# Moving four of the twelve shift instructions of a softmax group from ScalarE to VectorE

**Trace summary.** The page is one execution under the profiler, slowest core; times in us unless marked ns, Lnnn a source line. Parts: engine busy times, 40 slices in busy tenths (PEclk is TensorE's granted clock), DMA queues, the critical chain, the costliest instruction groups (busy, mean ns, idle before and its releaser), DMA issues.

```text
span 589.1 us, 7825 instructions; the slowest of 8 cores (581.7 to 589.1 us)
## 1 busy us (share of the span) xinstructions
PE 426.6 (72%) x2460; PEld 282.6 (48%) x2460; DVE 446.6 (76%) x726; ACT 394.9 (67%) x764; POOL 185.8 (32%) x189
## 2 busy tenths in 40 slices
PE   1349243438431779999759899986889995879996
PEld 1124111114220446666436566754667774657775
DVE  5745998897998688998977989899699836443442
ACT  1038565768552879999647999984788874536662
POOL 1270793957575340305040303244030404000000
PEclk9985555555655679999879899997989998889999
DMA  4610631111200052211000332210034350044210
GB/s 133 135 42 2 200 104 56 54 54 55 92 1 0 0 104 67 59 44 42 13 1 15 94 89 53 55 42 0 3 88 109 65 83 1 3 95 127 77 46 20
DMA packets 24693, 34.22 MB, mean 58 GB/s; under 512 B 5770, under 2 KB 22090, under 8 KB 24522
## 3 DMA queue, kind: packets, MB, share of 16 engines
q1 hardware_dynamic: 23596, 33.46, 22.3%
q10 hardware_dynamic: 1056, 0.26, 0.2%
HBM read 32.42 MB, written 1.28 MB: 57 GB/s over the span
## 4 chain that ended last, share of the span: by engine, by line
DVE 35%; PE 35%; ACT 14%; issue 9%; DMA 4%; POOL 1%; SPq 0%; ACTq 0%; DVEq 0%
PE bank L614 17%; PE bank L643 10%; DVE ee L1153 4%; DVE rsum L1155 4%; DVE q L1010 4%; DVE pat L1173 3%; DVE pf L1010 2%; ACT ai L797 2%; DVE th L1010 2%; ACT ee L811 2%; ACT pt L833 2%; ACT ai L825 2%; ACT lring L782 2%; ACT ee L805 1%; DVE xq L1010 1%
## 5 line engine op out<-in xcount | busy, mean ns | idle before, releaser
L643 PE MATMUL bank<-w,uring 128*128 128x192 f32 x576 | 115.0, 339 | 0.0
L643 PEld LDWEIGHTS bank<-w,uring 128*128 128x128 f32 x576 | 101.7, 200 | 7.5 <-issue 1.9
L927 POOL TENSOR_SCALAR ee<-ee,rs 128x187 f32<-128x187 f32 x96 | 60.0, 643 | 142.1 <-DVE rs L1159 142.0
L614 PE MATMUL bank<-tT,w1h 128*128 128x384 f16 x384 | 99.3, 342 | 3.3 <-ACT ai L825 2.5
L614 PE MATMUL bank<-tT,w1l 128*128 128x384 f16 x384 | 98.0, 338 | 0.0
L1276 DVE SCALAR_TENSOR_TENSOR uring<-lring,uring 128x384 f32<-128x384 f32 x96 | 55.1, 574 | 29.3 <-ACT lring L784 21.3
L782 ACT ACTIVATE lring<-bank,lift 128x384 f32<-128x384 f32 x96 | 55.6, 580 | 26.8 <-PE bank L614 23.4
L614 PE MATMUL bank<-tT,w1hR 128*128 128x384 f16 x192 | 65.2, 339 | 0.0
L704 ACT ACTIVATE uring<-bank 128x384 f32<-128x384 f32 x96 | 46.4, 483 | 24.7 <-PE bank L614 24.7
L784 ACT ACTIVATE lring<-lring,roof 128x384 f32<-128x384 f32 x96 | 59.3, 617 | 3.1
L797 ACT ACTIVATE ai<-ai,nmax 128x187 f16<-128x187 f16 x144 | 51.8, 443 | 4.7 <-DVE nmax L1010 4.7
(11 more groups left out here) (181 smaller groups left out, 811.4 us busy)
## 6 DMA issues: line engine op xcount, KB each, us to landing
lring<-w_rows SPq DMA_DIRECT2D x96, 96.0 KB, 3.4
wring<-w_rows SPq DMA_DIRECT2D x96, 96.0 KB, 3.1
lring<-in_w SPq DMA_DIRECT2D x4, 768.0 KB, 4.8
uring<-in_w SPq DMA_DIRECT2D x4, 768.0 KB, 4.8
w<-in_w SPq DMA_DIRECT2D x1, 2304.0 KB, 10.1
x<-in_x SPq DMA_DIRECT2D x8, 192.0 KB
ee<-in_wqk SPq DMA_DIRECT2D x1, 960.0 KB, 7.7
out<-res SPq DMA_DIRECT2D x8, 96.0 KB
```

Of the source, the lines that this page charges most:

```text
L614: last = mm(ps[:, 0:COLS], w[:, col:col + 128], T[:, j, :], start=n == 0, stop=n == 4)
L643: last = mm(o, slot_cols(u[t3 % RING][:, :], s), w2[:, t3, :], start=False, stop=t3 == TILES - 1, skip_group_check=True)
L927: last = G.tensor_scalar(ee[:, i, :], ee[:, i, :], rs4[:, i:i + 1], 1.0, ALU.mult, ALU.mult)
```

**Starting point.**

- median of 3 runs: 590.9 us
- profiled execution: time, span of its slowest core: 590.87 us, 589.1 us
- VectorE (DVE) busy: 446.6 us, 76%
- TensorE (PE) busy: 426.6 us, 72%
- ScalarE (ACT) busy: 394.9 us, 67%
- GpSimd (POOL) busy: 185.8 us, 32%
- chain that ended last: DVE 35%, PE 35%, ACT 14%, issue 9%, DMA 4%, POOL 1%

**Task.**

```python
def log_int_softmax(x, scale, bits=4):
    x_int = x / scale
    x_int = x_int - jnp.max(x_int, axis=-1, keepdims=True)
    n = 30.0
    x0_int = jnp.floor(-0.6931 / scale)
    x_int = jnp.maximum(x_int, n * x0_int)
    q = jnp.floor(x_int / x0_int)
    r = x_int - x0_int * q
    ...
h = _L0_tok_ref(x, L0_tok_w)
h = h + _L0_attn_ref(_layernorm(h), ...)     # 12 heads of 16, 192 channels
h = h + _L0_ffn_ref(_layernorm(h), ...)      # 16 experts, SwiGLU
```

**Modification.** Units 8 to 11 of each group are shifted by VectorE, with one `tensor_scalar` (add, then max with 0) each, right behind `nmax`; VectorE waits for `nmax` before the first of them. ScalarE keeps units 0 to 7, four a step. A new semaphore tells VectorE's quotient that its own four are done.

```diff
+SHIFT_ACT = 8
...
+        b_sub_dve = Signal("b_sub_dve", 3)
...
                     if t % 8 in SHIFT_STEPS:
                         for b, g in front_at(k, t):
-                            part, n = SHIFT_STEPS.index(t % 8), UNITS // len(SHIFT_STEPS)
+                            part, n = SHIFT_STEPS.index(t % 8), SHIFT_ACT // len(SHIFT_STEPS)
...
                 ts(nmax[:], rmax[:], -1.0, cc(CLAMP), ALU.mult, ALU.subtract).then_inc(sem, 1)
+                ve.wait_ge(*b_front.at(b, f + B_NEG))
+                plain(ve)
+                for i in range(SHIFT_ACT, UNITS):
+                    last = ts(sc16[:, i, :], sc16[:, i, :], nmax[:, i:i + 1], 0.0, ALU.add, ALU.max)
+                last.then_inc(b_sub_dve.sem, 1)
...
                 sem = b_front.sem
+                ve.wait_ge(*b_sub_dve.at(b, g))
                 ve.wait_ge(*b_sub.at(b, g))
```

**Predicted.** VectorE was taken to bound the kernel more than ScalarE. Terms: about +4 us ahead of the expert tiles, +3 and -2 beside them, -1 for smaller pieces, sum +4, so 595 us, 585 to 605 us 8 times in 10.

**Outcome.** Change in run time: +1.0%.

The changed kernel takes 597.9 us (median of four runs, 596.88 to 598.6) against 592.2 us before on the same chip (589.91 to 593.45): a ratio of 1.0104, 95% interval 1.008 to 1.0128, so about 6 us or 1% slower. The profiled execution took 596.88 us, its slowest core 595.1 us.

The account below looks back on a forecast made before the run.

Parts of the forecast that it names:

- 0.4 gained in the first: First group ahead of the expert tiles: ScalarE's shift is on the chain, so it gains 1.4 us less 1.0.
- VectorE bounds the kernel where the change acts: Where the shifts move: VectorE bounds more than ScalarE; chain mostly VectorE before the tiles, later three engines in turn.
- 17 us that it loses: ScalarE, all twelve groups: four shifts fewer a group at 0.36 us each, 1.4 us a group, 17 us.
- The price of 1.0 us a group: VectorE, each group: four operations at 0.2 us and 0.2 for the wait, 1.0 us, 12 us in all.
- all but one of the groups ahead of the tiles: Four or five groups ahead of the tiles: all but the first wait for VectorE, losing 1.0 to 1.5 us each, about +4.
- three groups lose 1.1 us and two gain from ScalarE's relief: Beside the tiles: three groups on VectorE's path lose 1.1 us each, about +3; about two on ScalarE's shift give -2.
- -2 us for two such groups: Beside the tiles, ScalarE's shift on the chain: 1.4 us each off, busy VectorE's added 1.0 takes most back, about -2.
- The strongest way to the other side: Beside the tiles: ScalarE's six shifts delay TensorE; most of nine groups gain 1.4 us, 582 us; faster by over 1%: 0.18.
- the prediction's warning that a group beside GpSimd could cost 3 us: Where GpSimd still scales the group before: VectorE's added operations may take 0.8 us each, making a group cost 3 us.

**Why the prediction was right on the time and wrong on where it came from.**

The prediction was 595 us, +4 us, within 585 to 605; measured were 597.9 us beside 592.2 before, about +6 us. That the total came near is luck: the prediction had +3.6 us in the first five groups, ahead of the expert tiles (0.4 gained in the first, about 4 lost in the others), and 0 in the seven beside them, and with the change in either part alone the kernel lost 0 and 5.8 us. The two errors cancelled.

**The main cause.** Beside the expert tiles VectorE is busy nearly without a gap from the row maximum to the end of the quotient (12.99 of 13.68 us in one group, and between 92 and 95% of the stretch in all seven on the slowest core). The four shifts and their wait add 0.93 us to its queue there, and seven groups lose 0.56 to 0.97 us each: 111.75 us became 117.95, +6.2 us. With VectorE's four operations added and ScalarE left with all twelve units, the same stretches came to 117.97 us and the kernel was 1.0% slower (ratio 1.0100, 1.006 to 1.0141); the changed kernel is 1.04% slower (1.008 to 1.0128). With the change in those seven groups alone it was 0.98% slower, and with the change in the first five alone equal (0.9999, 0.997 to 1.0028).

**That VectorE bounds the kernel where the change acts, more than ScalarE: right.** Taking the four units from ScalarE without giving them to anyone brought 2.8 us (ratio 0.9952, 0.9914 to 0.999) of the 17 us that it loses; giving VectorE four more without taking any from ScalarE cost 5.9 us.

**The price of 1.0 us a group (0.2 for each operation, 0.2 for the wait): right.** In the groups beside the tiles four shifts took 0.81 us, and the next instruction started 0.93 us later than before, 0.21 of it for the wait.

**That all but one of the groups ahead of the tiles wait for VectorE and lose 1.0 to 1.5 us each, +4 us: wrong.** The second lost 1.11 and the fifth 0.96, but the third and fourth 0.04 each: the shifts fell into idle time right behind the maximum, 1.88 us long in the third group and 3.53 us in the fourth. That VectorE stands on the chain for most of a stretch does not say that it has no gap where the new work goes. The first group gained 1.3 us where 0.4 was forecast: with VectorE's addition alone it grew by only 0.06 us (8.47 to 8.53), so VectorE has room there as well. The first five groups together were equal to before in the time, not +3.6 us.

**That beside the tiles three groups lose 1.1 us and two gain from ScalarE's relief, about 0 in all: wrong, and the larger error.** All seven lose. The step that failed was to read the chain as the one path that counts: a group whose chain did not run through VectorE was booked as a gain or at nothing. The chain before did run through ScalarE in one of those groups, the tenth of the twelve, with the shift as its largest piece of work; its shares by line from 357 to 375 us began

```profile
by line: issue 23.7%; ACT ai L797 21.2%; ACT lring L782 16.6%; ACT ai L828 7.7%; ACT lring L784 7.5%; ACT uring L704 7.3%; ACT qf L739 6.9%; ACT ai L825 6.7%; ACT pf L752 2.6%; ACT pt L833 1.2%; ACT of L840 0.8%; ACT hres L817 0.4%; ACTq L7
```

In that group ScalarE was busy 13.55 us and VectorE 12.99 us of the same 13.68 us. With a third of ScalarE's shifts gone and nothing added to VectorE, its stretch stayed at 13.56 us (median of the cores) to the hundredth; with four operations added to VectorE and nothing taken from ScalarE it became 14.40. So VectorE's own queue already filled that stretch, and the chain, which follows one path, showed the other. The prediction said that VectorE was busy there almost without a gap and still booked -2 us for two such groups, which its own prices did not give either: twice 1.4 less 1.0 is 0.8.

In the ninth group the chain ran through neither of the two, but through TensorE, and nothing was booked for it. Its chain by line from 329.43 to 342.46 us before; then the engines' busy time in the same stretch before and in the changed kernel, in the order length, PE, PEld, DVE, ACT, POOL; and a piece of the changed kernel's chain there:

```profile
by line: PE bank L614 49.7%; PE bank L643 31.4%; PE bank L637 9.0%; PE bank L657 4.0%; PE bank L556 3.8%; PE bank L660 3.0%; PE bank L686 1.9%
```

```profile
329.43:342.46 13.03, 13.03 (x77) 8.87 (x76) 12.40 (x20) 11.84 (x28) 0.12 (x1) 0.97 0.35 74
```

```profile
332.82:346.81 13.99, 11.86 (x61) 7.57 (x61) 13.22 (x23) 9.76 (x22) 0.00 (x0) 0.88 0.29 74
```

```profile
333.39 0.62 DVE ai L1012 x3
```

TensorE was busy for the whole stretch before, VectorE for 12.40 of 13.03 us, and the group lost 0.96 us all the same; the chain now runs through the added shifts. Nor did three groups beside the tiles have VectorE's maximum on the chain before: it stands there at 167, 280 and 387 us, and the first of these, the fifth group, lies ahead of the tiles.

**The strongest way to the other side, 582 us if ScalarE's six shifts in a row held up TensorE in most groups: ruled out** by the same kernel without VectorE's part, which is the most that the relief can give, and gave 2.8 us.

The Trainium skill, page "Perfetto Trace Analysis", section "Optimizing Scalar/DVE Operations", says that where VectorE is saturated, offloading some of its work to ScalarE may make sense. The change went the other way, and this case agrees: VectorE was busy for 76% of the span and 95% of the tenth group's stretch, it was given more, and the time rose. That ScalarE was busy for 99% of that stretch did not make its relief worth anything there.

What stays open: the addition alone and the relief alone come to +5.9 and -2.8 us in the times, +3.1 together, beside +6 for the change. Their intervals reach about 2.4 us to either side, so this is no clear contradiction. In the timelines of the seven groups beside the tiles the parts add up from the maximum to the quotient (+0.2 and +6.2, beside +6.2 for the change), but from the quotient to the sum they do not (-1.2 and -0.9, beside -0.8), so part of the relief seems to be lost there again. How much of it is left in the changed kernel is not measured to better than that.

**What to carry to other kernels.**

Where several engines are nearly full in a stretch, the chain shows only one of them; before work is moved, look at the receiving engine's idle time between the producer and the consumer of that very work, not at its mean share or at the chain. The value of a relief and the cost of an addition can be measured apart, with one kernel that leaves the work out on one engine and one that does it on both; here a 17 us relief was worth 3 us, and an addition of 11 us of busy time cost 6 us. Idle time right behind the producer took the small operations for nothing, and it can differ from stage to stage in one loop, so a placement can be right in some groups and wrong in others.

**What the runs showed of the hardware that was not expected.**

The same four shifts took 0.81 us in the groups beside the tiles, but 3.56 us in the fifth group, where GpSimd was at work. VectorE's and then GpSimd's timeline of the changed kernel, 168 to 175 us:

```profile
168.38 0.28 DVE L1012 TENSOR_SCALAR nmax<-rmax,consts 128x12 f32<-128x12 f32 x1
168.81 3.56 DVE L1012 TENSOR_SCALAR ai<-ai,nmax 128x187 f16<-128x187 f16 x4
172.28 0.54 DVE L1012 TENSOR_SCALAR pf<-pf 94x768 f32<-94x768 f32 x1
172.86 0.56 DVE L1012 TENSOR_SCALAR vt<-pf 94x768 bf16<-94x768 f32 x1
173.33 0.35 DVE L1012 TENSOR_SCALAR orr<-of 128x384 f16<-128x384 f32 x1
```

```profile
168.71 1.64 POOL L948 TENSOR_TENSOR w1l<-lring,w1h 128x768 f16<-128x768 f32 x1
170.31 1.63 POOL L949 TENSOR_TENSOR w1l<-lring,w1hR 64x768 f16<-64x768 f32 x1
```

The four end 0.4 us after GpSimd's second operation does. They are not equally long: each of the first two lasts as long as one operation of GpSimd and ends within 0.1 us of it, and the last two take 0.26 us each. The first two by themselves, from windows that hold no other:

```profile
168.81 1.61 DVE L1012 TENSOR_SCALAR ai<-ai,nmax 128x187 f16<-128x187 f16 x1
```

```profile
170.33 1.67 DVE L1012 TENSOR_SCALAR ai<-ai,nmax 128x187 f16<-128x187 f16 x1
```

Yet the group lost no more than the others, 0.96 us, because two operations behind them no longer met GpSimd. Before the change, 168 to 175 us:

```profile
168.62 0.55 DVE L1010 TENSOR_SCALAR pf<-pf 94x768 f32<-94x768 f32 x1
169.20 1.87 DVE L1010 TENSOR_SCALAR vt<-pf 94x768 bf16<-94x768 f32 x1
170.99 1.78 DVE L1010 TENSOR_SCALAR orr<-of 128x384 f16<-128x384 f32 x1
```

`vt` fell from 1.87 to 0.56 us and `orr` from 1.78 to 0.35. The wait belongs to the meeting, not to the instruction; an added operation that looks four times too long may only have taken over a wait that the next one had. So the prediction's warning that a group beside GpSimd could cost 3 us came true for the four operations (3.56 us) but not for the group. It was worked out from a row in which three 192-column operations took 2.49 us, read as 0.8 each while GpSimd scales the group before. They were not alike either: the first took 1.66 us and the other two 0.49 each, and GpSimd's scaling began only at 162.05 us, so the long one stood beside another operation. The first of the three and GpSimd's timeline, before the change:

```profile
160.58 1.66 DVE L1010 TENSOR_SCALAR th<-h,mv,rstd 128x192 f32<-128x192 f32 x1
```

```profile
160.26 1.80 POOL L921 TENSOR_TENSOR pf<-pf,vrow 94x768 f32<-94x768 f32 x1
162.05 1.31 POOL L927 TENSOR_SCALAR ee<-ee,rs 128x187 f32<-128x187 f32 x3
```

The Trainium skill, page "SBUF — State Buffer", section "Who interferes with whom", says that `tensor_scalar` of VectorE in a two-port mode and GpSimd exclude each other for a whole instruction. The rows here agree with that: the first two shifts, 1.61 and 1.67 us, each end just behind an operation of GpSimd of 1.64 and 1.63 us.
